# Limits of all taps, the low bound and the first image made in the offset convolution's stage, and three moves between rays

## What was changed

Between rays three things move. TensorE does the second chunk of block one ahead of the group moments' matmul. ScalarE makes the middle parts of a pair's first chunk ahead of the fifth logit sum. ScalarE's eight early shifted copies are issued in two fours, after the fourth and the fifth chunk.

```diff
@@ -465,10 +467,10 @@
         (far_s, far_t, far_lo, far_up, far_hat, far_last, far_sum, far_sig, far_x, far_y) = [
             prods[:, 2 + n, :] for n in range(10)]
 
-        def shifted_copies(engine, s, late):
+        def shifted_copies(engine, s, late, which=range(8)):
 
             split = (2 + F_EARLY * ROWS) * FW
-            for n in range(len(COPIES)):
+            for n in which:
                 k = (n + 4 * s) % len(COPIES)
                 sy, sx = COPIES[k]
                 by, q = sy * FW + sx, slice(CM * k, CM * (k + 1))
@@ -771,8 +773,8 @@
                     logit_sum(i, 2)
                     logit_sum(i, 3)
                     high_parts(i, 0)
+                    middle_parts(i, 0)
                     logit_sum(i, 4)
-                    middle_parts(i, 0)
                     hats(i, 1)
                     logit_sum(i, 5)
                     if before is not None:
@@ -825,9 +827,14 @@
                                                         chunk3(pb2[c % 2][:, s, 0:CH]), ACT.Relu,
                                                         bias=vec[:, V_FB:V_FB + 1])
                         last.then_inc(s_fe, 1)
-                        if c + 1 in (F_EARLY, NCH):
+                        if c + 1 == F_EARLY:
                             act.wait_ge(s_fe, at(i, NCH, c + 1))
-                            shifted_copies(act, 1, c + 1 == NCH)
+                            shifted_copies(act, 1, False, range(4))
+                        elif c == F_EARLY:
+                            shifted_copies(act, 1, False, range(4, 8))
+                        elif c + 1 == NCH:
+                            act.wait_ge(s_fe, at(i, NCH, c + 1))
+                            shifted_copies(act, 1, True)
 
                 def take_maps(i):
                     act.wait_ge(s_tb, at(i, 1, 1))
@@ -1399,7 +1406,7 @@
                 def between_rays(i):
 
                     one = i + 1 < pairs
-                    order = [("one", 0), ("norm", 0), ("one", 1), ("one", 2), ("gate", 0), ("f", 0), ("f", 1),
+                    order = [("one", 0), ("one", 1), ("norm", 0), ("one", 2), ("gate", 0), ("f", 0), ("f", 1),
                              ("f", 2), ("f", 3), ("one", 3), ("f", 4), ("f", 5), ("one", 4), ("f", 6), ("one", 5),
                              ("one", 6)]
                     for what, c in order:
@@ -1460,7 +1467,17 @@
                 maps_back(pairs - 1)
 
 
```

```diff
+                here = a["base"]
+                with nc.allow_non_contiguous_dma(reason="one number for each partition"):
+                    sp.dma_start(is_x[:, :], bass.AP(tensor=here.tensor, offset=1, ap=[[0, M // 2], [SP, 2], [1, 1]]))\
+                      .then_inc(s_pos, 16)
+                sp.dma_start(numbers[:, :], a["rtab"][:, RB:RB + H]).then_inc(s_pos, 16)
+                sp.dma_start(weights[:, :], a["gvec"][:, 0:18]).then_inc(s_pos, 16)
+                sp.dma_start(lim_par[:, :], a["lim_par"][0:2, :]).then_inc(s_pos, 16)
                 load(sp, 0, TAPS_A)
                 load(sp, 1, TAPS_A)
-                here = a["base"]
-                for j in range(STRIPS):
-                    sp.dma_start(low[:, j * SP:(j + 1) * SP],
-                                 bass.AP(tensor=here.tensor, offset=j * N * 2 * SP,
-                                         ap=[[0, M // 2], [SP, 2], [1, SP]])).then_inc(s_pos, 16)
                 for g in range(2, NG_OFF):
                     load(sp, g, TAPS_A)
                 sp.wait_ge(s_z, 1)
@@ -1537,6 +1569,9 @@
                             pe.wait_ge(s_of, n - 7)
                         nc.tensor.matmul(pq[n % 8][:, 0:CH], w[:, :], shifted[g][:, c * ROWS:(c + 1) * ROWS, :],
...
+                pe.wait_ge(s_of, NG_OFF * NCH)
+                pe.wait_ge(s_end, 1)
+                nc.tensor.transpose(pq[0][0:2, 0:M], ends[:, :], ident[0:M, 0:M]).then_inc(s_lt, 1)
...
@@ -1562,6 +1597,13 @@
                         if c == 2 and g > 0:
                             store(g - 1)
                 store(NG_OFF - 1)
+                act.wait_ge(s_pos, 64)
+                act.wait_ge(s_zi, 1)
+                act.wait_ge(s_m, 16 * 2 * STRIPS)
+                for h in range(2):
+                    rs_ = slice(h * RROWS // 2, (h + 1) * RROWS // 2)
+                    nc.scalar.activation(centre[:, rs_, :], strips[0][:, rs_, :], ACT.Copy, scale=weights[:, 0:1])\
+                        .then_inc(s_half, 1)
                 for n in range(NG_OFF):
                     act.wait_ge(s_st[n], 16)
 
@@ -1569,9 +1611,18 @@
             def _(dve):
                 v = nc.vector
                 v.memset(image[:, :], 0.0)
-                dve.wait_ge(s_pos, 16 * STRIPS)
-                v.tensor_scalar(low[:, :], low[:, :], -1.0, -1.0, ALU.mult, ALU.add)
+                dve.wait_ge(s_pos, 64)
+
+                v.tensor_scalar(minus[:, 0:1], is_x[:, :], -1.0, None, ALU.mult)
+                v.tensor_scalar(minus[:, 1:2], is_x[:, :], -1.0, None, ALU.add)
                 dve.drain().then_inc(s_zi, 1)
+                across = numbers[0:M, :].unsqueeze(1).to_broadcast([M, H, W])
+                down = numbers[0:M, :].unsqueeze(2).to_broadcast([M, H, W])
+                grid = low[:, :].rearrange("p (r c) -> p r c", c=W)
+                v.tensor_scalar(grid, down, minus[:, 1:2], -1.0, ALU.mult, ALU.add)
+                dve.drain()
+                v.scalar_tensor_tensor(grid, across, minus[:, 0:1], grid, ALU.mult, ALU.add)
+                dve.drain()
                 for g in range(NG_OFF):
                     for c in range(NCH):
                         here = off[g][:, cols(c)]
@@ -1581,9 +1632,34 @@
 
                         v.scalar_tensor_tensor(here, low[:, cols(c)], float(H + 1), here, ALU.add, ALU.min)\
                          .then_inc(s_cl, 1)
```

```diff
@@ -1742,6 +1790,7 @@
                 act.wait_ge(s_c, nconst)
                 act.wait_ge(s_zi, 1)
                 act.wait_ge(s_one, 1)
+                act.wait_ge(s_lim, 1)
                 act.wait_ge(s_m, 16 * 2 * STRIPS)
 
                 def tap_weights(k):
@@ -1759,9 +1808,9 @@
                     nc.scalar.activation(here, here, ACT.Relu, scale=-1.0, bias=one[:, :]).then_inc(s_hat, 1)
 
                 def position_hats(k):
-                    act.wait_ge(s_lim, k + 1)
-                    ylo = act.value_load(lim_i[1:2, 0:1], min_val=RB - H, max_val=RB + H)
-                    xlo = act.value_load(lim_i[3:4, 0:1], min_val=RB - W, max_val=RB + W)
+                    ylo = act.value_load(lim_i[1:2, 2 * k:2 * k + 1], min_val=RB - H, max_val=RB + H)
+                    xlo = act.value_load(lim_i[1:2, 2 * k + 1:2 * k + 2], min_val=RB - W, max_val=RB + W)
+                    act.wait_ge(s_off[k % 3], (k // 3 + 1) * 16 * 2 * STRIPS)
                     hats_at(hats[:, k % 2, 0:WX, :], k, 1, xlo, WX)
                     hats_at(hats[:, k % 2, WX:, :], k, 0, ylo, TWICE)
                     return ylo
@@ -1770,10 +1819,6 @@
                     hats_at(late_hats[:, :, :], k, 0, ylo + TWICE, WY - TWICE)
 
                 tap_weights(1)
...
 
-                def range_ends(slot):
-                    for m in range(2):
-                        here = raw[:, slot, m, :]
-                        v.tensor_reduce(ends[:, 2 * m:2 * m + 1], here, AX.X, ALU.max)
-                        last = v.tensor_reduce(ends[:, 2 * m + 1:2 * m + 2], here, AX.X, ALU.min, negate=True)
-                    last.then_inc(s_end, 1)
-
-                def limits(count):
-
-                    dve.wait_ge(s_lt, count)
-                    v.tensor_reduce(lim[:, :], pt[0:4, 0:P], AX.X, ALU.max)
-                    dve.drain()
-
-                    v.tensor_scalar(whole[:, :], lim[:, :], ROUND, None, ALU.add)
-                    dve.drain()
-                    v.tensor_scalar(whole[:, :], whole[:, :], ROUND, None, ALU.subtract)
-                    dve.drain()
-                    v.tensor_tensor(lim[:, :], lim[:, :], whole[:, :], ALU.is_gt)
-                    dve.drain()
-                    v.tensor_tensor(lim[:, :], lim[:, :], whole[:, :], ALU.add)
-                    dve.drain()
-                    v.tensor_scalar(lim_i[:, :], lim[:, :], lim_par[:, 0:1], lim_par[:, 1:2], ALU.mult, ALU.add)
-                    dve.drain().then_inc(s_lim, 1)
-
-                dve.wait_ge(s_held, 1)
-                range_ends(0)
-                limits(1)
-                dve.wait_ge(s_held, 2)
-                range_ends(1)
-                for h in range(2):
-                    dve.wait_ge(s_half, h + 1)
-                    r = slice(h * RROWS // 2, (h + 1) * RROWS // 2)
-                    v.scalar_tensor_tensor(centre[:, r, :], strips[1][:, r, :], gvec[:, 9:10], centre[:, r, :],
-                                           ALU.mult, ALU.add)
+                dve.wait_ge(s_lim, 1)
                 dve.drain().then_inc(s_seam, 1)
+                dve.drain().then_inc(s_half, 1)
                 with dve.Fori(0, 3) as ki:
```

(14 more changed lines are left out.)

## The computation

```python
# x: (32, 64, 56, 56) float32; four residual blocks one after the other, each on a group-normalised input
x = x + binary_conv3x3(_gn(x))                       # block one
x = x + ray_deformable_conv(_gn(x))                  # block two: 9 taps, scale and mask from convolutions
x = x + dynamic_depthwise_conv(_gn(x))               # block three: f = relu(conv_w x), kernels from the mean
x = x + _L3_conv_ref(_gn(x), ...)                    # block four, below

def _forward(x, w_off, b_off, w_def, b_def, gamma, beta):
    avgmap = jnp.mean(x, axis=1, keepdims=True)
    maxmap = jnp.max(x, axis=1, keepdims=True)
    catmap = jnp.concatenate([maxmap, avgmap], axis=1)
    off = conv3x3(catmap, w_off) + b_off[None, :, None, None]       # 18 channels: 9 taps, y and x
    off = off.reshape(B, 9, 2, H, W)
    py = ys[None, None, :, None] + ki[None, :, None, None] - 1.0 + off[:, :, 0]
    px = xs[None, None, None, :] + kj[None, :, None, None] - 1.0 + off[:, :, 1]
    vals = _bilinear_gather(catmap, py, px)                          # (B, 2, 9, H, W), zero outside
    conv = jnp.einsum('bckhw,ock->bohw', vals, w_def.reshape(1, 2, 9)) + b_def[None, :, None, None]
    mu, var = jnp.mean(conv, axis=(0, 2, 3), keepdims=True), jnp.var(conv, axis=(0, 2, 3), keepdims=True)
    bnout = (conv - mu) * jax.lax.rsqrt(var + 1e-05) * gamma + beta
    return x * jax.nn.sigmoid(bnout)
```

## The kernel as it stood

| what | value |
|---|---|
| time, median of 3 | 4365.95 us |
| the profiled execution: its own time, its span | 4367.03 us, 4365.3 us |
| granted clock of TensorE, mean | 0.916 of full speed |
| PE, DVE, ACT, POOL busy | 82%, 76%, 30%, 35% of the span |
| L1060 DVE products of the rays | 1832.6 us busy, idle before 172.0 us |
| L1320 PE taps of the rays | 1721.3 us busy |
| first clip of the offsets, first sampling product, last pair's stage end | 3689.58, 3767.61, 3618.66 us from the start |
| VectorE idle before the low bound (L1573), for its DMA | 53.57 us |
| L1820 DVE minima of the offsets, beside the maxima of L1819, x22 | 21.1 us |
| the two clips of a chunk in the offset stage | one chunk every 1.23 us |
| TensorE starts the third group of the offset convolution, after waiting for its maps | 3695.62 us, 32.38 us |
| a chunk of the logit convolution (L1254 x18), most of the times | 2.48 us |
| L1848 DVE addition of the first image, two halves | 6.05 us |
| TensorE waits for moments (L1221) from 300 to 3500 us | 48.2 us, 17 times |
| TensorE waits for the low parts' DMA, the same stretch | 39.4 us, 15 times |

### Its profile

The page is one execution under the profiler, slowest core; times in us unless marked ns, Lnnn a source line. Parts: engine busy times, 40 slices in busy tenths (PEclk is TensorE's granted clock), DMA queues, the critical chain, the costliest instruction groups (busy, mean ns, idle before and its releaser), DMA issues. The chain is left out here.

```text
span 4365.3 us, 79686 instructions
## 1 busy us (share of the span) xinstructions
PE 3582.7 (82%) x31952; PEld 1494.0 (34%) x31952; DVE 3298.4 (76%) x4302; ACT 1317.3 (30%) x2222; POOL 1519.0 (35%) x995
## 2 busy tenths in 40 slices
PE   4999999999999999999999999999999973245313
PEld 2433333333333434343434343434343421122100
DVE  3969696969686878787878787878786853778874
ACT  1323131313141414141413141414141411445428
POOL 2626252525353535353535353535353300000000
PEclk9999999999999999999999999999999986677755
DMA  2020202020202020202020202020202027200119
GB/s 55 22 55 22 55 22 54 23 54 21 56 21 56 20 57 20 57 20 57 20 57 20 57 20 57 20 57 20 56 13 47 15 51 115 101 19 16 53 52 386
DMA packets 103406, 218.45 MB, mean 50 GB/s; under 512 B 46672, under 2 KB 84048, under 8 KB 95272
## 3 DMA queue, kind: packets, MB, share of 16 engines
q1 hardware_dynamic: 88733, 171.52, 14.7%
q10 hardware_dynamic: 14208, 41.00, 5.4%
HBM read 74.13 MB, written 60.87 MB: 31 GB/s over the span
## 5 line engine op out<-in xcount | busy, mean ns | idle before, releaser
L1060 DVE TENSOR_TENSOR prods<-pb,windows 128x896 f32<-128x896 f32 x1792 | 1832.6, 1081 | 172.0 <-PE pb L1298 168.5
L1320 PE MATMUL po<-prods,w 64*64 64x448 f32 x14784 | 1721.3, 536 | 8.2 <-ACT taken L788 7.4
L1298 PE MATMUL pb<-parts,sel_p 64*64 64x448 bf16 x7168 | 750.3, 366 | 82.5 <-DMA parts<-low 44.5
L650 POOL TENSOR_SCALAR x_bin<-x_in,bin_s,bin_t 64x784 bf16<-64x784 f32 x240 | 715.9, 2983 | 46.6 <-issue 46.6
L1320 PEld LDWEIGHTS po<-prods,w 64*64 64x64 f32 x14784 | 621.5, 133 | 321.9 <-issue 152.2
L1298 PEld LDWEIGHTS pb<-parts,sel_p 64*64 64x64 bf16 x7168 | 221.8, 105 | 907.3 <-DVE prods L1060 700.3
L788 ACT ACTIVATE taken<-po 64x448 f32<-64x448 f32 x224 | 120.7, 539 | 1065.6 <-PE po L1320 1064.3
L1395 PE MATMUL po<-prods,wdyn 128*64 128x448 f32 x1792 | 354.9, 546 | 20.7 <-DVE x_cur L1005 9.5
L659 POOL TENSOR_TENSOR rest<-hat 64x448 f32<-64x448 f32 x112 | 127.7, 1140 | 537.7 <-ACT hat L745 537.7
L1237 PE MATMUL po<-x_bin,w 128*64 128x448 bf16 x2880 | 285.7, 354 | 0.0
L629 POOL TENSOR_TENSOR rstd<-var_eps,neg_half 128x1 f32<-128x1 f32 (+1 forms) x49 | 29.3, 599 | 689.9 <-DVE var_eps L921 687.9
(11 more groups left out here) (184 smaller groups left out, 4188.4 us busy)
## 6 DMA issues: line engine op xcount, KB each, us to landing
x_in<-in_x SPq DMA_DIRECT2D x112, 224.0 KB, 2.7
x_scratch<-x_cur SPq DMA_DIRECT2D x16, 1568.0 KB, 5.1
out<-y SPq DMA_DIRECT2D x16, 1568.0 KB, 17.4
front<-x_scratch SPq DMA_DIRECT2D x12, 1568.0 KB, 12.8
prods<-windows ACTq DMA_DIRECT2D x128, 97.5 KB, 7.8
prods<-windows SPq DMA_DIRECT2D x128, 97.5 KB, 8.1
parts<-high SPq DMA_DIRECT2D x448, 14.0 KB, 1.8
parts<-mid SPq DMA_DIRECT2D x448, 14.0 KB, 1.8
```

The source lines that it names most:

```text
L650: nc.gpsimd.tensor_scalar(x_bin[n][copy * C:(copy + 1) * C, 1 + r:1 + r + H // 4, 1 - copy:1 - copy + W], chunk3(x_ins[i % 2][q, :])[:, r: ...
L1060: v.tensor_tensor(duo_slots(c, t).rearrange("p h (r c) -> p h r c", c=W), pb2[(i * BC + c * NDUO + t) % 2][:, :, 0:CH] .rearrange("p h (r ...
L1298: last = mm(bank(i, n, place(t, half))[s * C:(s + 1) * C, :], sel_p[rows_of, 8 * s + t % 8, :], parts[number % 2][rows_of, t // 8, :], sta ...
L1320: last = mm(po[s != half][half * C:(half + 1) * C, 0:CH], w1[rows_of, k, :], at_q, start=q == half, stop=q == NGROUPS - 1)
```

## A guess before measuring

TensorE was taken to set the pace between rays, VectorE the end of the sampling; 57 + 6 - 5 = 58, plus 118 between rays, made 176 us less, so 4190 us, range 4165 to 4245.

## Timing with the edit

New time over old: 0.9671, so faster.

The changed kernel takes 4221.61 us (median of 4 runs, 4213.46 to 4223.68) against 4364.36 us before (median of 4): the ratio is 0.9671, with a 95% interval of 0.9658 to 0.9684. That is 143 us less. It lies in the forecast range of 4165 to 4245 us, 32 us above the forecast time of 4190.

What follows compares the result with a forecast made beforehand.

Steps and rivals of the forecast that it cites:

- TensorE's two waits between rays: Between rays: waits for group moments (3.41 us) and low parts (2.59) go with their slow matmuls, 4.8 us each per pair.
- The clock's share: Between rays, 15 pairs: 120 to 130 us if both slow stretches go, 80 to 90 if only the waits do.
- The price named for the later moments: Between rays: moments and normalised image now come last, taking about 1 us a pair off the 3.4 + 2.4.
- The split of the shifted copies: Between rays: only moves waits; ScalarE frees a bank earlier, the last early copy is issued about 1 us later.
- the work taken out of the sampling: Sampling, where VectorE sets the end: reductions and limits leave, together 57 us, and the first image's addition, 6 us.
- ten limits: Sampling: ten times the limits leave VectorE, 1.5 us each, 15 us.
- the first image's addition: Sampling: the addition of the first image leaves, 6 us.
- The term for the reductions: Sampling: 22 maxima, 21.2 us, and as many minima of the same length leave VectorE, 42.3 us together.
- The offset stage: Stage receiving ten reductions, the last transpose and the image: 3 us shorter to 12 longer.
- the third group's maps: Offset stage: they come late, and after them three groups with reductions need 47 us on VectorE.

## Looking back

### Why the prediction was right, and where it was not

The forecast was 4190 us with a range of 4165 to 4245; the kernel took 4221.6. What it said of the stretch between the rays is shown by runs. What it said of the sampling failed: it put 63 us on the work taken out of there (57 and 6), and the sampling became 26.5 us shorter up to the end of the taps.

**The main cause: TensorE's two waits between rays, and the slow matmuls that each left behind.** The stretch between the start and the end of the ray pairs became 123 us shorter of 146 in the traces, and two moves alone bring 116 us in runs. With TensorE's order alone changed, the second chunk of block one ahead of the group moments, the kernel took 4306.6 instead of 4365.4 us, 59 less; with the middle parts alone ahead of the fifth logit sum it took 4308.5, 57 less. The prediction had put 4.8 us a pair on each of the two; the runs give 3.9 and 3.8 for each of 15 pairs. It went on with 8.5 us a pair for both, which is 127 us, and used 118 in its sum, without a working for that figure; it came out close.

**The clock's share was rightly seen as a doubt.** The prediction had 120 to 130 us if wait and slow matmuls went together, 80 to 90 if only the waits did. In the stretch with the 3.4 us wait the granted clock fell from 2.4 to 1.2 GHz (0.76 of full speed on average), and the chunk behind the gap took 6.0 us instead of 3.6, at 0.58. That filling the gap restores the clock was shown alone: with the matmuls of the same chunk done once more in the gap, to no use, and the useful ones at their old place, the granted clock was 1.00 and the kernel was 26 us shorter. Over the whole changed kernel the same matmuls took 54 us less. The Trainium skill, "TensorE: Matmul & The Clock Gate", section "What's actually happening", says that "the default state is throttled, and activity releases the throttle"; this agrees with the run in which useless matmuls made the kernel 26 us faster. The short waits that remained ahead of the logit convolution, 0.58 us for the maps' transpose and 0.25 us for the low parts, left the clock at 2.4 GHz (1.00).

**What came back.** The price named for the later moments was there: a wait of 0.7 us for the gate's mean in most pairs, 10.7 us in all between 300 and 3400 us. The prediction took about 1 us a pair off for it.

**The split of the shifted copies only moved waits, as forecast.** Without the split the kernel took 4222.4 us, with it 4221.6. With it TensorE waits 20 us less for ScalarE's evictions (7.1 instead of 27.3) and 21 us more for the copies' transfer (22.2 instead of 1.6). The reason given, that the last early copy would be issued about 1 us later, is not what the trace shows: at the pair looked at, it is issued 0.3 us earlier, counted from ScalarE's first eviction. The copies arrive at the same time either way, 35.5 and 35.3 us after the start of block one's first chunk, with the DMA engines fully busy for the last 14 us, and TensorE waits for them there or earlier for ScalarE.

**The step that failed: that the work taken out of the sampling would come off the time in full.** The prediction held that VectorE's busy time sets the end there, and put 57 us on 44 reductions and ten limits, and 6 on the first image's addition. The nine taps became only 17.2 us shorter, and the way to the first product 9.3. The term for the reductions was also somewhat large in itself: it added up durations of 0.96 us, but they start 0.88 us apart, so that 44 of them fill 38.7 us and not 42.3.

The 36 reductions inside the taps were long, but nearly free. At the end of a tap VectorE's sequencer comes to branches (are there rows or columns further out?). After the last of them, which takes 56 ns, the trace has no instruction of it for 3.3 to 3.6 us in eight of the nine taps, and in two taps 2 us pass between two earlier branches, where the others have 0.6. The remaining tap is the one with further columns. The profile shows no other engine that VectorE waits for there. Before, the reductions had been handed over ahead of these branches and ran meanwhile. With them gone the idle time ahead of the nine image copies grew from 12.5 to 38.1 us, and that ahead of the further columns of one tap from 0.4 to 4.9: 30 of the 32 us that the reductions had filled. With four reductions put back into each tap of the changed kernel the two fell to 12.2 and 1.2 us, the taps grew by 1.9 us, and the kernel took 4222.1 us, 0.5 more. The Trainium skill, "Perfetto Trace Analysis", section "Sequencer Loop", bears on this: the sequencer pushes an engine's instructions into a queue, and starts control instructions itself; the run with the reductions put back, in which 32 us of them cost 1.9, agrees. What the sequencer does in the 3.3 to 3.6 us behind the branch is open; no run changed the branches.

What the taps did gain is mostly what stood between the image copy and the next product: summed over the eight places 58.0 us became 42.2. At the second tap 6.9 us became 4.8, of which the chain of the limits is 1.5, and one register load of six is gone.

**The way to the first product** fell from 28.2 to 18.9 us, 9.3 us less, although some 16 us of work had gone from it: eight reductions (7.0), two chains of limits (3.0) and the addition (6.1). Now ScalarE sets it, as its rows in the changed kernel show:

```profile
3622.56 0.69 ACT L1798 ACTIVATE diag<-ident,gvec 128x128 f32<-128x128 f32 x2 [16.20 <-DMA gvec<-in_gvec]
3624.00 3.46 ACT L1805 ACTIVATE hats<-raw,rtab 128x784 f32<-128x784 f32 x4 [0.74 <-issue]
3627.54 2.91 ACT L1808 ACTIVATE hats<-hats,one 128x3136 f32<-128x3136 f32 x1
3630.36 2.61 ACT L1805 ACTIVATE hats<-raw,rtab 128x784 f32<-128x784 f32 x3
3633.05 2.26 ACT L1808 ACTIVATE hats<-hats,one 128x2352 f32<-128x2352 f32 x1
```

It waits for the constants' DMA and then makes both sets of hats, until 3635.3, and the first product starts at 3635.66.

**The offset stage** kept its length, 117.6 to 118.1 us, in the forecast band of 3 shorter to 12 longer, but for a reason the prediction had wrong. It expected the third group's maps to come late, as they had with a wait of 32 us before. They came 54 us after the image's clearing began instead of 74, and TensorE waited 3.2 us for them:

```profile
3552.81 7.10 PE L1570 MATMUL pq<-im,w_off 126*126 126x448 f32 x14 [3.20 <-DMA im<-map_scratch]
```

SyncE's queue, which issues 25 of these loads, suggests why. Before, it had issued the low bound's four transfers ahead of the third group's, and the 15 loads behind them took it 36.1 us to issue; without these four it issued all its 25 in 11.4 us:

```profile
3628.49 36.10 SPq L1498 DMA_DIRECT2D im<-map_scratch  x15
3499.34 11.35 SPq L1528 DMA_DIRECT2D im<-map_scratch  x25
```

That the four transfers held the queue up is read from this order and was not run alone. VectorE instead is busy almost without a pause from the first clip, at 3529.4, to the end of the first image, at 3616.3. Two reductions of a group took 6.7 us, where 7 was the estimate. The first group's maps came later, 28 instead of 19 us after the clearing began; whether the four small loads now ahead of them, or the faster issue of all the loads, is behind that was not tried.

With the offset stage and the sampling changed alone the kernel took 4341.8 us, 22 less than before, where the prediction had 58. That difference of 36 us is the whole miss of 32; the rest was made good between the rays, where the traces show 123 us and the sum had 118.

### What to carry to other kernels

Look at what the matmuls behind a short TensorE wait cost, not only at the wait: here two waits of 3.4 and 2.6 us a pair each left a chunk of matmuls 2.2 to 2.4 us longer behind them, so that moving one independent chunk, and one small ScalarE copy, brought 116 us where the column of waits had 88 (48.2 and 39.4), although some of the waiting came back elsewhere. Before counting a VectorE instruction in a loop with data-dependent branches as time to be won, look at the branches behind it: where the sequencer needs microseconds for them, the instruction may cover these, and taking it out leaves an idle stretch of nearly its length. And a move that frees one engine earlier brings nothing where a transfer that is waited for behind it comes no sooner; here it was worth 0.8 us, less than the runs of one kernel differ.

### What the runs showed of the hardware that was not expected

36 VectorE reductions, 32 us of its time, could be put into a loop of nine taps for 0.5 us of median time (1.9 us in the taps of the profiled runs), because they run while the sequencer goes through the branches behind them, after the last of which the trace shows none of its instructions for 3.3 to 3.6 us in eight of the nine taps. And 540 useless matmuls between rays made the kernel 26 us faster, as the clock stayed at 2.4 GHz.
